# One pass of a latent-attention layer: the small transposes, fusions and attends gathered into four slots of a pair, the outputs spread one to a slot, and the drain reordered

## What was changed

The float32 work moves into four slots: the whole first attend stands in slot 0 (before: 0 and 1), the whole second in slot 9 (before: 9, 10 and 11), and the four small transposed blocks stand two and two in slots 3 and 5, together with the fused weights (before: one each in slots 2 to 5, the fused weights in 2 and 3). Queries move from slots 4, 5, 12, 13 to 6, 7, 10, 11. The outputs of a pair, which stood in slots 6, 7, 8, 14 and four in 15, stand one each in 8, 12, 13, 14, 15 and, one pair later, 1, 2 and 4. The evictions, VectorE's transposes and ScalarE's copies are moved to fit. In the last pair the first attend stands in slot 14. In the drain the fused weights come ahead of the last transposes, and transposes of x, router products and the first base product are interleaved in another order, with the copies of x earlier.

```diff
 def turned_in(g, u):
-    return (g, u - LAG) if u >= LAG else (g - 1, u - LAG + UNITS)
+    if g < PAIRS and u in (3, 5):
+        return [u - 3, u - 2]
+    n = u - LAG if g < PAIRS else u - LAG + UNITS
+    return [n] if g >= PAIRS - 1 and n >= LAST_FAR else []
...
+def outputs_in(g, u):
+    if g + 1 < PAIRS:
+        return {8: (0,), 12: (1,), 13: (2,), 14: (3,), 15: (4,)}.get(u, ())
+    return {8: (0,), 12: (1,), 13: (2, 3), 15: (4, 5, 6, 7)}.get(u, ())
...
 # TensorE, filler(g, u)
                 if u == 0 and old:
                     start_attend0(g - 1)
-                    attend(g - 1, 0, 0, 2)
-                if u == 1 and old:
-                    attend(g - 1, 0, 2, 4)
-                if u == 2 and nxt:
+                    attend(g - 1, 0, 0, 4)
+                if u in (1, 2, 4) and g >= 2:
+                    output(g - 2, {1: 5, 2: 6, 4: 7}[u], g)
+                if u == 3 and nxt:
                     fuse_q(g + 1, g)
-                if u == 3 and old:
+                if u == 5 and old:
                     fuse_out(g - 1, g)
-                if u in (4, 5) and nxt:
-                    query(g + 1, 0, u - 4, g)
...
+                if u in (6, 7) and nxt:
+                    query(g + 1, 0, u - 6, g)
                 if u == 9 and old:
                     start_attend1(g - 1, g)
-                    attend(g - 1, 1, 0, 2)
-                if u == 10 and old:
-                    attend(g - 1, 1, 2, 4)
-                if u == 11 and old:
-                    attend(g - 1, 1, 4, 8)
-                if u in (12, 13) and nxt:
-                    query(g + 1, 1, u - 12, g)
+                    attend(g - 1, 1, 0, 8)
+                if u in (10, 11) and nxt:
+                    query(g + 1, 1, u - 10, g)
...
 # VectorE, extra(g, u), as it is after
+                if u == 0 and old:   turn_far(g - 1, 13), turn_far(g - 1, 14)
+                if u == 1 and old:   turn_far(g - 1, 15), scale_attended(g - 1, 0)
+                if u == 2 and g >= 2: add_output(g - 2, 5, g), add_output(g - 2, 6, g)
+                if u == 9:           add_output(g - 1, 0, g), turn_far(g, 8), invert(g, 0), turn_far(g, 9)
+                if u in (11, 12):    turn_far(g, u - 1)
+                if u == 13 and nxt:  turn_far(g, 12)
+                if u > 9 and old:    add_output(g - 1, i, g) for i in outputs_in(g, u)
...
 # drain, TensorE
-            for i in range(T):
-                down(i)
-                if i + 2 < T:
-                    turn_x1(i + 2)
-            for i in range(3):
+            down(0)
+            turn_x1(2)
+            down(1)
+            turn_x1(3)
+            down(2)
+            down(3)
+            turn_x1(4)
+            base(0)
...
 # drain, ScalarE
                 if i == 3:
                     round_attended(PAIRS - 1, 1)
+                    copy_x1(0)
+                    copy_x1(1)
                 if i >= 4:
-                    copy_x1(i - 4)
+                    copy_x1(i - 2)
```

More of the change, by code:

```diff
@@ L79, in turned_in, with output_job @@
 def turned_in(g, u):
-    return (g, u - LAG) if u >= LAG else (g - 1, u - LAG + UNITS)
+    if g < PAIRS and u in (3, 5):
+        return [u - 3, u - 2]
+    n = u - LAG if g < PAIRS else u - LAG + UNITS
+    return [n] if g >= PAIRS - 1 and n >= LAST_FAR else []
 def slot_jobs(g, u):
-    pair, unit = turned_in(g, u)
-    names = [f"t{unit}_{c}" for c in range(pieces(unit))] if pair >= 0 and not far(pair, unit) else []
+    names = [f"t{unit}_{c}" for unit in turned_in(g, u) for c in range(pieces(unit))]
     nxt, old = g + 1 < PAIRS, g >= 1
     if g == 0:
-        names += {0: ["A_1"], 1: ["B_1"], 3: ["v_0", "v_1"]}.get(u, [])
-    names += ["m"] * (u == 2 and nxt) + ["n"] * (u == 3 and old)
+        names += {0: ["A_1"], 1: ["B_1"], 4: ["v_0", "v_1"]}.get(u, [])
+    if g >= 2:
+        names += {1: ["p_5"], 2: ["p_6"], 4: ["p_7"]}.get(u, [])
+    names += ["m"] * (u == 3 and nxt) + ["n"] * (u == 5 and old)
     if nxt:
-        names += {4: ["a_0"], 5: ["b_0"], 12: ["a_1"], 13: ["b_1"]}.get(u, [])
+        names += {6: ["a_0"], 7: ["b_0"], 10: ["a_1"], 11: ["b_1"]}.get(u, [])
     if old:
-        names += {6: ["o_0"], 7: ["o_1"], 8: ["o_2"], 14: ["o_3"], 15: ["o_4", "o_5", "o_6", "o_7"]}.get(u, [])
+        names += [f"o_{i}" for i in outputs_in(g, u)]
     return names
+def outputs_in(g, u):
+    if g + 1 < PAIRS:
+        return {8: (0,), 12: (1,), 13: (2,), 14: (3,), 15: (4,)}.get(u, ())
+    return {8: (0,), 12: (1,), 13: (2, 3), 15: (4, 5, 6, 7)}.get(u, ())
 def query_job(n, c, h):
     return f"{('AB' if n == 0 and c == 1 else 'ab')[h]}_{c}"
+def output_job(n, i, g):
+    return f"{'p' if n == g - 2 else 'o'}_{i}"
 def evictor(name):
@@ L121, in plan @@
         else:
-            names = [n for u in range(LAG) for n in slot_jobs(g, u) if n[0] == "t"] + ["n"] + [f"o_{i}" for i in range(T)]
+            names = ["n"] + [n for u in range(LAG) for n in slot_jobs(g, u) if n[0] == "t"] + [f"o_{i}" for i in range(T)]
         for name in names:
@@ L153, in turned_at @@
 def turned_at(pair, unit):
-    return done_at(pair if unit < UNITS - LAG else pair + 1, f"t{unit}_{pieces(unit) - 1}")
+    return done_at(pair, f"t{unit}_{pieces(unit) - 1}")
 def build(nc, xT, xres, wq_down, wk, qw, ow, tables, ident, ident16, mask16, rank_tab, ffn_w, bias, out):
@@ L590, in turn @@
             def turn(g, u):
[L591 to L600, removed]
+                for unit in turned_in(g, u):
+                    pe.wait_ge(exped, UNITS * min(g, PAIRS - 1) + unit + 1)
+                    for c in range(pieces(unit)):
+                        o = open_job(g, f"t{unit}_{c}")
+                        for j in blocks(unit, c):
+                            mm = pe.transpose(o[:, (j - 4 * c) * P:(j - 4 * c + 1) * P],
+                                              probs(unit)[:, j * P:(j + 1) * P], id32[:, :])
+                        mm.then_inc(job_done, 1)
             def attend(n, c, lo, hi):
@@ L626, in output @@
                     pe.wait_ge(exped, END)
-                o = open_job(g, f"o_{i}")
+                o = open_job(g, output_job(n, i, g))
                 a, b = att_hi[:, i * P:(i + 1) * P], att_lo[:, i * P:(i + 1) * P]
@@ L674, in filler @@
                     query(0, 1, u, 0)
-                if g == 0 and u == 3:
+                if g == 0 and u == 4:
                     value_rows(0)
@@ L679, in filler @@
                     start_attend0(g - 1)
-                    attend(g - 1, 0, 0, 2)
-                if u == 1 and old:
-                    attend(g - 1, 0, 2, 4)
-                if u == 2 and nxt:
+                    attend(g - 1, 0, 0, 4)
+                if u in (1, 2, 4) and g >= 2:
+                    output(g - 2, {1: 5, 2: 6, 4: 7}[u], g)
+                if u == 3 and nxt:
                     fuse_q(g + 1, g)
-                if u == 3 and old:
+                if u == 5 and old:
                     fuse_out(g - 1, g)
-                if u in (4, 5) and nxt:
-                    query(g + 1, 0, u - 4, g)
[L689 to L694, removed]
+                if u in (6, 7) and nxt:
+                    query(g + 1, 0, u - 6, g)
                 if u == 9 and old:
                     start_attend1(g - 1, g)
-                    attend(g - 1, 1, 0, 2)
-                if u == 10 and old:
-                    attend(g - 1, 1, 2, 4)
-                if u == 11 and old:
-                    attend(g - 1, 1, 4, 8)
-                if u in (12, 13) and nxt:
-                    query(g + 1, 1, u - 12, g)
-                if u == 13 and not nxt:
-                    start_attend0(g)
[L706 to L712, removed]
+                    attend(g - 1, 1, 0, 8)
+                if u in (10, 11) and nxt:
+                    query(g + 1, 1, u - 10, g)
+                if u == 14 and not nxt:
+                    start_attend0(g)
+                    attend(g, 0, 0, 4)
+                if old:
+                    for i in outputs_in(g, u):
                         output(g - 1, i, g)
@@ L745, in _ @@
                     filler(g, u)
+            fuse_out(PAIRS - 1, PAIRS)
             turn(PAIRS, 0)
             turn(PAIRS, 1)
-            fuse_out(PAIRS - 1, PAIRS)
             for i in range(4):
@@ L804, in _ @@
                 output(PAIRS - 1, i, PAIRS)
-            for i in range(T):
-                down(i)
-                if i + 2 < T:
-                    turn_x1(i + 2)
-            for i in range(3):
+            down(0)
[6 more added lines that the diff above has]
+            base(0)
+            turn_x1(5)
+            down(4)
+            turn_x1(6)
+            down(5)
+            turn_x1(7)
+            down(6)
+            down(7)
+            for i in range(1, 4):
                 base(i)
@@ L817, in _ @@
             pe.wait_ge(w_lo_set, 3)
-            base(3)
-            for i in range(4):
+            base(4)
+            for i in range(5):
                 lora_up(i)
-            for i in range(4, T):
```

(101 more changed lines are left out.)

## The program it belongs to

```python
# 1024 tokens of width 512; 32 heads; QL = 192, KVL = R = 64, DN = DV = 128; all float32
c_q  = x @ w_q_down
q    = [rope(c_q @ w_q_up_rope), (c_q @ w_q_up_nope) @ w_uk]        # per head, 64 + 64
key  = [rope(x @ w_k_rope), x @ w_kv_down]                          # shared by all heads
p    = softmax(causal(q @ key.T / sqrt(DN + 64)))
out  = ((p @ c_kv) @ w_uv.T) @ w_out                                # per head, summed
x    = layernorm(x + out)
ff   = x @ W_base.T + b + 2 * sum over the top 2 of 8 experts of weight * (x @ A.T) @ B.T
x    = layernorm(x + ff)
```

## The kernel as it stood

| | before |
|---|---|
| median of three | 691.6 us |
| the profiled execution's own time | 694.35 us |
| its span in the trace | 692.5 us |
| TensorE (PE) busy | 651.3 us, 94% |
| VectorE (DVE) busy | 545.6 us, 79% |
| ScalarE (ACT) busy | 468.2 us, 68% |
| GpSimd (POOL) busy | 435.6 us, 63% |
| mean granted TensorE clock | 0.988 |

### Profiler output for the unedited kernel

The page is one execution under the profiler, slowest core; times in us unless marked ns, Lnnn a source line. Parts: engine busy times, 40 slices in busy tenths (PEclk is TensorE's granted clock), DMA queues, the critical chain, the costliest instruction groups (busy, mean ns, idle before and its releaser), DMA issues.

```text
span 692.5 us, 11061 instructions
## 1 busy us (share of the span) xinstructions
PE 651.3 (94%) x3215; PEld 442.8 (64%) x3215; DVE 545.6 (79%) x1209; ACT 468.2 (68%) x1008; POOL 435.6 (63%) x390
## 2 busy tenths in 40 slices
PE   7967999999999999999999999999999999978795
PEld 3555666666767676767666766766666766554674
DVE  1578688888888888888888888888888887857574
ACT  1357768685958586868686777778685858473623
POOL 1024968687776868695959595959676777203650
PEclk9989999999999999999999999999999999999999
DMA  8446748465666656474737483748474646740003
GB/s 302 126 109 183 181 119 194 134 168 163 154 176 145 185 132 186 121 206 116 204 104 212 102 217 95 182 125 191 122 184 147 168 129 170 213 112 16 1 1 121
DMA packets 91514, 102.37 MB, mean 148 GB/s; under 512 B 13888, under 2 KB 74688, under 8 KB 91200
## 3 DMA queue, kind: packets, MB, share of 16 engines
q1 hardware_dynamic: 85696, 93.81, 50.8%
q10 hardware_dynamic: 5760, 7.87, 3.9%
HBM read 35.83 MB, written 2.23 MB: 55 GB/s over the span
## 4 chain that ended last, share of the span: by engine, by line
PE 60%; POOL 10%; ACT 8%; DVE 7%; DMA 6%; issue 5%; SPq 3%; ACTq 0%; POOLq 0%; DVEq 0%
PE bank_ps L606 14%; PE bank_ps L583 9%; PE bank_ps L585 7%; PE bank_ps L587 7%; DMA swp<-raw 3%; POOL swp L1068 3%; POOL raw L1072 3%; POOL raw L1069 3%; PE bank_ps L629 2%; PE bank_ps L723 2%; SPq L451 2%; PE bank_ps L630 2%; PE bank_ps L631 2%; ACT far_sb L901 2%; PE bank_ps L564 2%
## 5 line engine op out<-in xcount | busy, mean ns | idle before, releaser
L1196 DVE CUSTOM_DVE_ANT_0 bank_ps<-bank_ps,maskrow 128x128 f32<-128x128 f32 (+7 forms) x256 | 194.9, 762 | 81.7 <-PE bank_ps L587 80.1
L901 ACT ACTIVATE far_sb<-bank_ps,low_col 128x1024 f32<-128x1024 f32 (+3 forms) x128 | 121.8, 951 | 94.3 <-DVE low_col L1196 94.2
L606 PE MATMUL bank_ps<-turned,values 128*64 128x512 f32 (+3 forms) x768 | 142.3, 500 | 2.0 <-ACT turned L917 2.0
L583 PE MATMUL bank_ps<-key_hi,q_hi 128*128 128x512 f32 (+5 forms) x384 | 124.5, 378 | 13.2 <-ACT far_sb L901 5.1
L1214 DVE STREAM_TRANSPOSE far_sb<-far_sb 128x1024 f32<-128x1024 f32 (+3 forms) x124 | 127.8, 1040 | 0.5
L583 PEld LDWEIGHTS bank_ps<-key_hi,q_hi 128*128 128x128 f32 x384 | 66.8, 190 | 84.5 <-issue 55.9
L1068 POOL TENSOR_TENSOR swp<-swp,cos_sin 64x512 f32<-64x512 f32 x60 | 77.0, 1284 | 56.9 <-DMA swp<-raw 51.9
L585 PE MATMUL bank_ps<-key_lo,q_hi 128*128 128x512 f32 (+5 forms) x384 | 111.5, 345 | 0.0
L587 PE MATMUL bank_ps<-key_hi,q_lo 128*128 128x512 f32 (+5 forms) x384 | 111.0, 343 | 0.0
L1079 POOL TENSOR_TENSOR q_lo<-raw,q_hi 128x512 fp32r<-128x512 f32 x60 | 76.6, 1287 | 53.5 <-ACT q_hi L856 52.3
L606 PEld LDWEIGHTS bank_ps<-turned,values 128*64 128x64 f32 x768 | 48.5, 136 | 68.0 <-issue 61.2
(11 more groups left out here) (166 smaller groups left out, 1089.4 us busy)
## 6 DMA issues: line engine op xcount, KB each, us to landing
turned<-far_sb SPq DMA_DIRECT2D x192, 128.0 KB, 2.9
turned<-far_sb SPq DMA_DIRECT2D x180, 96.0 KB, 2.2
turned<-far_first SPq DMA_DIRECT2D x192, 56.0 KB, 2.0
qw_sb<-in_qw SPq DMA_DIRECT2D x16, 576.0 KB, 4.2
ow_sb<-in_ow SPq DMA_DIRECT2D x16, 576.0 KB, 6.1
att<-inv_rows SPq DMA_DIRECT2D x64, 128.0 KB, 3.3
swp<-raw ACTq DMA_DIRECT2D x120, 64.0 KB, 2.5
y<-in_x SPq DMA_DIRECT2D x1, 2048.0 KB, 12.3
```

The costliest lines, as they stand in the source:

```text
L583: pe.matmul(o, q_hi[:, h, qs], key_hi[:, h, keys], start=True, stop=False)
L606: mm = pe.matmul(bank_ps[R * h:R * h + R, ATT_BANK, s:], values[:, j, :], turned_keys(c, h, j), start=(j == 0), stop=(j == 4 * c + 3))
L901: act.activation(o, scores, ACT.Exp, scale=-1.0, bias=low_col[:, u:u + 1], accum_out=sum_col[:, u // 8, column(u):column(u) + 1]).then_inc ...
L1196: dve.tensor_tensor_reduce(out=o, in0=o, in1=maskrow[:, S - width(u):], scale=-SCALE, scalar=BIG, op0=ALU.add, op1=ALU.min, accum_out=low_ ...
```

## Timing with the edit

Change in run time: +1.6%.

The kernel after takes 703.42 us (702.76 to 705.72, four runs), the kernel before beside it 691.67 us: a ratio of 1.0161, 95% interval 1.0136 to 1.0185. It is slower by 11.7 us, outside the predicted range.

The account below looks back on a forecast made before the run. TensorE, busy 94% of the span, was taken to bound the kernel. From 691.6 us, 18 us off (15 in the pairs, 3 in the drain) plus 9 us of VectorE waits gave 682.6, predicted as 682; range 670 to 699 us.

Parts of the forecast that it names:

- Gathering the float32 work: In the pairs: five fewer float32 groups on TensorE, at 0.2 us each, save 1.0 us a pair, 15 us over 15 pairs.
- Copies of x earlier and a base product between: In the drain: of 4.6 us waited for copies of x, 3 us are taken back.
- VectorE falls behind in slots 12 and 13: Slots 12 and 13: VectorE needs 2.5 us where TensorE has 1.8; 0.6 us of new wait a pair, 9 us in all.
- The strongest way to the other side: Slots 10 to 3: TensorE waits 1.6 us a pair for exponentials, 24 us, about 698 us; chance of slower by over 0.2%: 0.24.

## Afterwards

### Why the prediction was wrong

The main cause: the change took about 3 us of TensorE's work out of slots 12 to 3 of each pair and left VectorE and ScalarE nearly all the work that they do there. TensorE can run only two scores ahead, so the stretch now goes at their pace. TensorE had 16.48 us there before, with no wait; after, it has 13.4 us and waits 2.5 us. In slots 12 to 15 VectorE is busy for 8.02 of 8.12 us, and in slots 0 to 3 ScalarE for 7.71 of 7.83. Slots 4 to 11 grew by 2.0 us, and a pair by 1.4 us. With TensorE's order left as it is after, and only the queues relieved (most of three transposes left out on VectorE, ScalarE's copies of diagonal groups later, the additions of the late outputs 5 and 6 earlier), the kernel took 678.5 us, ratio 0.977 to the kernel before, where the change alone has 1.016; slots 12 to 15 fell from 8.12 to 7.10 us and slots 0 to 3 from 7.83 to 6.84. The kernel before had only 1.0 us of waits in 13 pairs, so it had hardly anything to gain from such a relief; that was not run.

Step by step:

- *Gathering the float32 work saves about 0.2 us for each of five groups, 1.0 us a pair.* This held in size, as far as a sum can show it: without its waits a pair after would be some 34.9 us, against 36.26 before, 1.3 us less. With the queues relieved a pair took 36.0 us, 1.0 of it still waits, which leaves 35.0. No run has a pair without waits. The saving was spent on waits.
- *Copies of x earlier and a base product between give 3 us in the drain.* Right in its sign: the 4.6 us of waits for these copies are gone, and the last pair and the drain together are 7.8 us shorter. The last pair was reordered too, and no run parts the two.
- *VectorE falls behind in slots 12 and 13, which costs 0.6 us a pair, as two banks of scores hide the rest.* This is the step that failed: the mechanism was named, its size was not. The waits are 2.7 us a pair, so the term was 38 us over 14 pairs and not 9. Two things were missed. First, the two banks hid next to nothing: the prediction's own figures make VectorE 1.4 us late over the two slots (2.5 against 1.8 us in each), measured are 0.72 and 0.59 us, and TensorE waits 1.24 us at slots 14, 15 and 0, nearly all of it. Second, slots 2 and 3 add 1.3 us of waits behind ScalarE's copies (2.1 us in a row ahead of the exponential of slot 0), and nearly as long a queue stands behind them on VectorE, whose late additions hold the banks of the ring. ScalarE stood in no term of the sum.
- *The strongest way to the other side: VectorE and ScalarE fall behind from slot 10 to slot 3, 1.6 us a pair, about 698 us.* This is what happened, from slot 14 to slot 5 and with 2.7 us. By the same sum, 691.6 less 15 for the gathering, less 8 for the last pair and the drain, plus 38, the time is 706.6 us; 703.4 were measured. It should have been the likeliest case: VectorE's work in slots 12 to 15 (8.0 us) against TensorE's (6.9 us, 8.12 less 1.24 of waits) would have shown it.

The relief on either side shows why a single look misled. With most of three transposes left out the kernel took 689.5 us, and the waits at slots 2 and 3 stayed; with ScalarE's copies moved alone it took 706.0 us, and the waits for exponentials at slots 2 and 3 turned into waits for banks and one of 0.43 us for the copies themselves. With both it took 692.7 us. Only with the late additions earlier too, and the copies spread so that nothing waited for them, did slots 0 to 3 get shorter by 1.0 us. Undoing one moved piece did not help either: with the second attend split again it took 722.5 us (slots 10 and 11 then held queries and attend, and its scaling stood in the full stretch), with the last four outputs back in slot 15 704.8 us, and with the second half's queries alone back in slots 12 and 13 722.3 us. The kernel before with nothing but that attend gathered took 726.8 us. With the queries back in slots 12 and 13 and the attend split it took 706.5 us; the waits from slot 12 to slot 1 were gone then, and those at slots 2 and 3 had grown to 1.85 us. This also shows that the sum over slots 12 to 3 is too coarse: TensorE had more work there than either queue (15.6 us against 13.95 and 13.51), but ScalarE was busy for 7.80 of 8.35 us in slots 0 to 3.

The Trainium skill, page "Perfetto Trace Analysis", section "Optimization Strategy", says that the most contended engine can change over time within a kernel. The windows of the trace after the change agree: TensorE is busy for 21.49 of 21.69 us in slots 4 to 11, VectorE for 8.02 of 8.12 us in slots 12 to 15, and ScalarE for 7.71 of 7.83 us in slots 0 to 3.

### What to carry to other kernels

Where one engine can run only a few steps ahead of those that follow it, add up each engine's work over stretches of slots that are little longer than that lead, and not over the whole loop: moving filler out of a stretch saves only down to the next queue, and is paid in full where it is put. Move filler and the followers' work together. When the relief of one queue only changes the name of the wait, look for a second queue of the same length, and relieve both in one run before the first is acquitted.

### What the runs showed of the hardware that was not expected

Around a float32 group the float32r passes are slower: in the kernel before, the score pass behind an attend took 0.52 us to the next start and the one ahead of the next attend 0.50, against 0.41 between. But a pass behind a wait is slower too: the first pass of slot 14's scores took 0.41 us to the next start after the change, behind a wait of 0.17 us, and 0.30 before, with none:

```profile
355.64 0.46 PE L583 MATMUL bank_ps<-key_hi,q_hi 128*128 128x320 f32 x2
355.94 0.46 PE L585 MATMUL bank_ps<-key_lo,q_hi 128*128 128x320 f32 x2
```

```profile
367.94 0.56 PE L599 MATMUL bank_ps<-key_hi,q_hi 128*128 128x320 f32 x2 [0.17 <-ACT far_sb L910]
368.35 0.45 PE L601 MATMUL bank_ps<-key_lo,q_hi 128*128 128x320 f32 x2
```

So a wait here costs about 0.1 us beyond the time that the view gives it, the 2.7 us a pair are rather too low, and that the change of number format alone makes the passes around an attend slower is not shown.

A long float32 group has a cost of another kind: 4.40 us without scores for VectorE in the kernel before with the attend gathered. And a wait can be put down to the wrong engine: in the run with ScalarE's copies moved, 0.50 us is given to an exponential that had ended 1.9 us earlier, and what ended just ahead was VectorE's addition, which frees a bank of the ring.
